# Moving the steps of self attention and of the q/k head within a software-pipelined body

### Which function is being tuned?

```python
for layer in (L0, L1, L2, L3):          # L1: windowed self attention
    h = norm(x)
    q, k, v = split_heads(h @ W_qkv)    # L3: q and k are also rotated
    s = einsum('bqhd,bkhd->bhqk', q, k) * scale
    s = where(mask, s, min)             # L3 only
    x = x + gate * (softmax(s) @ v) @ W_proj
    x = x + gate * cross_attention(norm(x), ctx)
    x = x + gate * mlp(norm(x))
```

### Which lines change?

A outside layer 1 has 33 steps. They stood from 0.05 to 0.835 and stand from 0.095 to 0.856. H has 8 steps. The first stays at 0.45 and the last (v) at 0.9; the six between are drawn together, so that the seventh step, with the last part of the split (L1288), goes from 0.793 to 0.716. Layer 1's A and the second H of the program keep their places.

```diff
@@ places(which, lb, others) @@
     if which == "A":
-        return [-0.01] + spread(n - 1, 0.05, 0.86) if lb[0] == 1 else spread(n, 0.05, 0.86)
+        return [-0.01] + spread(n - 1, 0.05, 0.86) if lb[0] == 1 else spread(n, 0.095, 0.88)
...
     if lb == SEQ[1]:
         return spread(n, -0.2, 0.0)
-    return spread(n - 1, 0.45, 0.85) + [0.9]
+    return spread(n - 1, 0.45, 0.76) + [0.9]
```

### What does the profiler show before the change?

One profiled execution on the slowest core, in us unless ns is written; L12 is line 12 of the kernel. 1 busy time (PEld: TensorE's weight loads), 2 busy tenths in 40 slices (PEclk: granted clock), 3 DMA queues, 4 the chain that ended last, 5 costly groups with the idle time before them and its releaser, 6 DMA issues.

```text
span 1777.3 us, 26361 instructions
## 1 busy us (share of the span) xinstructions
PE 1468.6 (83%) x9534; PEld 613.5 (35%) x9534; DVE 1190.8 (67%) x4062; ACT 787.9 (44%) x954; POOL 317.0 (18%) x397
## 2 busy tenths in 40 slices
PE   4877889898878687777887786998989899899976
PEld 3112233333445454343332332323233243333343
DVE  5977777543348788897689775767777585764141
ACT  0053446564235353332554553555535455456513
POOL 2001111112121414112212101121211212101020
PEclk9577899898899897886878898898989899899988
DMA  6202020000000002001000202020010201000000
GB/s 225 54 3 56 1 56 1 3 1 1 10 1 30 1 1 55 1 1 49 8 1 23 67 1 62 1 56 2 11 47 1 56 1 44 13 1 9 7 7 6
DMA packets 23528, 43.22 MB, mean 24 GB/s; under 512 B 5915, under 2 KB 16219, under 8 KB 23016
## 3 DMA queue, kind: packets, MB, share of 16 engines
q1 hardware_dynamic: 22824, 36.43, 7.4%
q10 hardware_dynamic: 576, 5.11, 0.7%
HBM read 30.44 MB, written 11.08 MB: 23 GB/s over the span
## 4 chain that ended last, share of the span: by engine, by line
PE 45%; DVE 28%; ACT 8%; issue 7%; DMA 5%; SPq 5%; POOL 2%; another core or an unknown queue 0%; DVEq 0%; POOLq 0%; ACTq 0%
PE ps L866 8%; DVE mx L1656 7%; PE ps L846 4%; PE ps L1031 3%; SPq L577 3%; PE ps L1044 3%; PE ps L754 3%; PE ps L955 3%; PE ps L913 3%; PE ps L854 3%; ACT ptc L1213 2%; DVE ps L1653 2%; ACT pt L1119 2%; DVE cmx L1678 2%; PE ps L880 2%
## 5 line engine op out<-in xcount | busy, mean ns | idle before, releaser
L1119 ACT ACTIVATE pt<-ps 128x1024 f32<-128x1024 f32 x384 | 385.2, 1023 | 414.7 <-PE ps L846 255.1
L1656 DVE TENSOR_REDUCE mx<-ps 128x1 f32<-128x512 f32 x512 | 322.9, 680 | 105.3 <-PE ps L754 104.6
L754 PE MATMUL ps<-kstack,qstack 48*128 48x512 bf16 x768 | 231.1, 441 | 67.7 <-DVE mx L1656 42.6
L1653 DVE CUSTOM_DVE_ANT_0 ps<-ps,smask 128x512 f32<-128x512 f32 x256 | 171.4, 714 | 82.4 <-PE ps L754 82.1
L866 PE MATMUL ps<-pt,vs 128*18 128x512 f32 x1536 | 218.5, 643 | 2.2 <-ACT pt L1119 2.2
L846 PE MATMUL ps<-qstack,kstack 51*128 51x512 bf16 x768 | 170.1, 419 | 50.2 <-DMA qstack<-m_parts 29.9
L754 PEld LDWEIGHTS ps<-kstack,qstack 48*128 48x128 bf16 x768 | 52.6, 96 | 289.8 <-issue 120.4
L1678 DVE TENSOR_REDUCE cmx<-ps 128x8 f32<-128x616 f32 x96 | 76.2, 796 | 84.8 <-PE ps L913 43.4
L955 PE MATMUL ps<-e,kwide 64*77 64x512 f32 x384 | 94.9, 609 | 3.7 <-ACT ptc L1213 2.5
L1031 PE MATMUL ps<-gact,w 128*128 128x512 f32 x160 | 87.3, 673 | 9.8 <-DVE wmx L1678 3.2
L846 PEld LDWEIGHTS ps<-qstack,kstack 51*128 51x128 bf16 x768 | 38.1, 95 | 162.2 <-issue 50.0
(11 more groups left out here) (253 smaller groups left out, 2385.2 us busy)
## 6 DMA issues: line engine op xcount, KB each, us to landing
qk_parts<-split SPq DMA_DIRECT2D x72, 128.0 KB, 2.4
qstack<-qk_parts SPq DMA_DIRECT2D x48, 96.0 KB
kstack<-qk_parts SPq DMA_DIRECT2D x48, 96.0 KB
qstack<-qk_parts SPq DMA_DIRECT2D x48, 64.0 KB
kstack<-qk_parts SPq DMA_DIRECT2D x48, 64.0 KB
w<-in_w ACTq DMA_DIRECT2D x1, 1856.0 KB, 10.2
w<-in_w ACTq DMA_DIRECT2D x1, 1728.0 KB, 14.1
qstack<-qk_parts SPq DMA_DIRECT2D x48, 32.0 KB
```

Of the source, the lines that this page charges most:

```text
L754: pe.matmul(take(*key)[:, :], qstack[r:r + STACK_Q, j * N + t * P:j * N + (t + 1) * P], kstack[r:r + STACK_Q, j * N:(j + 1) * N], start=Tr ...
L1119: act.activation(pt[:, o_p:o_p + 2 * N], bank_of(*key)[:, :], ACT.Exp, scale=SCALE)\
L1653: dve.tensor_tensor_reduce(bank[:, :], bank[:, :], smask[:, t * N:(t + 1) * N], 1.0, TAKEN, ALU.add, ALU.max, m1).then_inc(*emptied(*key))
L1656: dve.tensor_reduce(m1, bank[:, :], AX_X, ALU.max).then_inc(*emptied(*key))
```

### What were the times without the change?

| | |
|---|---|
| time, median of 3 | 1767.63 us (1766.15 to 1769.77) |
| the profiled execution, own time | 1779.24 us |
| its span | 1777.3 us |
| PE busy | 1468.6 us (83%) |
| DVE busy | 1190.8 us (67%) |
| ACT busy | 787.9 us (44%) |
| chain that ended last | PE 45%, DVE 28%, ACT 8%, issue 7%, DMA 5%, SPq 5% |
| granted clock of TensorE, mean | 0.87 |
| one body of layer 3 (L854 first in the chain of waits at 1305.95 and 1412.20 us) | 106.3 us |
| PE busy in 1112 to 1201 us, 1201 to 1290, 1290 to 1379 | 81.8, 80.1, 80.5 of 89 us |

### What was predicted before the run?

TensorE, nearly full, was taken to lose time at body seams waiting for SyncE's queue: 29.9 us for maxima plus 12.1 for stacks, 42.0 together. With 40% as net gain, 1767.6 - 17 = 1751 us, range 1734 to 1770.

### Faster or slower?

The changed kernel took 1798.12 us, the median of 6 runs (1793.65 to 1799.28), against 1770.85 us for the kernel before in 6 runs. The medians are 27.3 us apart. The profiled execution took 1799.2 us, its span is 1797.4 us, 20.1 us more than before; by either figure the changed kernel is slower.

The account below looks back on a forecast made before the run.

Parts of the forecast that it names:

- The queue as the bound of the seam: Layer 3 seam: SyncE's chain of split, stack loads and maxima holds TensorE 1.80 us ahead of Y, 3.02 us ahead of A.
- One seam taken for all: The layer 3 seam stood for the span's waits: 29.9 us for maxima in 11 seams, 12.1 us for stacks in 6.
- How far A's end moves: Layer 3 seam: A's end moves back 2.3 us to about 1393.7, so stack loads leave 3.4 us ahead of 1397.07.
- the wait for the stacks: TensorE's wait ahead of Y, 1.80 us at the layer 3 seam, 12.1 us over the span; said to be covered.
- The wait for the maxima: TensorE's wait ahead of A, 3.02 us at the layer 3 seam, 29.9 us over the span; said to be covered.
- The 40% taken as net: 17 us of the 42.0 us of waits taken as gain, since A leaves the body's head and its steps come closer later.
- The strongest way to the other side: A packed into 0.76 of the body, head dry: 4 us in each of 12 bodies, 1774 us; chance of slower 0.13.

### Why was the prediction wrong?

The main cause of the loss is that A, the self attention, now ends later in the body. Its last step releases the loads of the next stacks of q and k, so these loads left later than before at the seams where they had been early, and TensorE waits for them at all eight seams. (H's split is that of q and k into bf16 parts, Y are the score maxima, R is the projection and the cross attention; R's first step marks the start of a body.) With A's end put back alone the ratio to the kernel before fell from 1.0122 to 1.0023 (1781.33 us). With H's split sooner and A untouched it was 0.9883 (1754.72 us), and with A's late end added to that alone it was 1.0188 (1809.18 us). A's late start added alone gave 1.0023, so it costs too, but less. The two costs don't add up: 3.1% and 1.4% apart, 2.4% together. Once A's end is late, starting it late as well adds no cost (1.0188 and 1.0122, with intervals that overlap). The table gives TensorE's waits and state in the profiled executions (idle is span less busy time of TensorE).

| kernel | time ratio | waits for stacks | for maxima | idle of TensorE | granted clock |
|---|---|---|---|---|---|
| before | 1 | 12.1 us | 29.9 us | 308.7 us | 0.870 |
| H's split sooner | 0.9883 | 0 | 18.6 | 295.1 | 0.874 |
| H sooner, A's start later | 1.0023 | 0 | 3.9 | 317.5 | 0.877 |
| H sooner, A's end later | 1.0188 | 10.8 | 29.6 | 330.0 | 0.866 |
| the whole change | 1.0122 | 11.2 | 3.6 | 319.6 | 0.863 |

**The queue as the bound of the seam.** The prediction said that SyncE's queue (split, stack loads, maxima) holds TensorE twice at a seam of layer 3, and that the split was what started it. For that seam this was right, and the run with H's split moved alone shows it: the waits for the stacks vanish and the three bodies with A of batches 0 to 2 of layer 3 fall from 315.6 to 299.4 us.

**One seam taken for all.** The prediction let that one seam stand for all, and this step failed. At some seams A's end was already what the loads waited for. This is one of layer 2 in the kernel before, where they leave behind A's last values matmul and 9.7 us ahead of R's first step (L997):

```profile
1075.05 1.05 PE L866 MATMUL ps<-pt,vs 128*18 128x512 f32 x8 [0.22 <-ACT pt L1119]
...
1076.15 2.25 SPq L577 DMA_DIRECT2D qstack<-qk_parts  x6
...
1085.88 0.94 PE L997 MATMUL ps<-w,condB 128*128 128x128 f32 x6
```

This is how far ahead of R's first step the stack loads leave (us), at the eight seams where both the A and the H concerned are moved, read in the same way from the five traces and named by that R (layer, batch):

| kernel | 0,0 | 0,1 | 2,0 | 2,1 | 2,2 | 2,3 | 3,0 | 3,1 |
|---|---|---|---|---|---|---|---|---|
| before | 3.7 | 9.3 | 6.9 | 9.7 | 4.4 | 3.5 | 4.4 | 4.4 |
| H's split sooner | 7.4 | 9.5 | 7.1 | 9.7 | 9.7 | 9.7 | 10.0 | 10.0 |
| H sooner, A's start later | 6.4 | 9.5 | 7.1 | 9.7 | 9.7 | 9.7 | 10.0 | 10.0 |
| H sooner, A's end later | 5.2 | 5.3 | 5.3 | 5.3 | 5.3 | 5.3 | 5.3 | 5.3 |
| the whole change | 5.2 | 5.3 | 5.3 | 5.3 | 5.3 | 5.3 | 5.3 | 5.3 |

At three seams (0,1; 2,0; 2,1) H's earlier split alone moves the loads by some 0.2 us or less: A's end already stood in the way there. At these three the change sent the loads out later than before (9.3, 6.9 and 9.7 to 5.3), and at the other five it gained 0.9 to 1.8 us instead of the 3.7 to 6.2 us of H's move alone. TensorE waited for the stacks at none of those three seams before, and at all eight after.

**How far A's end moves.** The prediction did say that the loads would then wait for A's end, and they do: they leave 0.1 us behind A's last values matmul (1416.32 and 1416.39 us). But it took A's move of 0.021 of a body for 2.3 us, and so had the loads leave 3.4 us sooner. This step failed as well. Seen from R's first step of the next body, A's end moved from 10.0 to 5.4 us ahead of it, 4.7 us, and the loads went out 0.9 us sooner (4.4 and 5.3 us ahead). Positions order the steps; they are not times. Between A's old last position (0.835) and the new one (0.856) stand one step of Y (0.845) and one of the cross attention (0.846), and these two now run first. So the wait for the stacks, said to be covered, is 11.2 us against 12.1. Most of what H's move had opened, A's end shut again.

**The wait for the maxima.** Said to be covered, and it nearly is: 29.9 to 3.6 us. But the gain of this was not there. A began 10.7 us behind R's first step instead of 10.1, so the seam was no shorter: steps of other streams that had run behind A's first ones now ran ahead of them. With H's split moved alone A began 5.5 us behind that step. The row by stretches of the kernel before for the 10.5 us behind R's first step (start:end, us, then busy time of PE, PEld, DVE, ACT, POOL, granted clock, DMA share, GB/s):

```profile
1401.50:1412.00 10.50, 5.25 (x30) 2.59 (x28) 6.42 (x21) 0.60 (x1) 3.85 (x6) 0.67 0.42 100
```

and that of the changed kernel:

```profile
1421.70:1432.20 10.50, 7.51 (x38) 4.26 (x34) 8.56 (x29) 0.60 (x1) 4.15 (x6) 0.67 0.37 88
```

TensorE is busy 7.51 us instead of 5.25, and the granted clock is 0.67 in both, a mean of its two levels of 1.2 and 2.4 GHz: two thirds of either stretch are at the low level.

**The 40% taken as net.** The prediction took 17 us of 42.0 as gain. This net was a guess. What it named as an offset (nothing to fill the waits of the others at the head, A's steps closer together later) was the right mechanism, mis-sized: the waits of the transposes (L880) for the values of the cross attention went from 1.2 to 12.7 us, those of A's scores (L846) for the maxima of the cross attention from 6.2 to 15.1, and those of the cross attention's scores (L913) for A's exponentials came new with 12.5, 32.9 us more in all. L913 waits 6.2 us less for those maxima (8.1 to 1.9), which leaves 26.7 us. With A's end put back the three are 12.3, 10.1 and 12.6 us, with A's start put back instead 1.1, 13.3 and 6.7: the first comes with the late start, the other two with either move. This eats the 26.3 us saved on the wait for A's rows of maxima.

**The strongest way to the other side.** It was priced at 1774 us with a guessed 4 us for each of 12 bodies. The direction was this one; the measured cost of A's whole move, from the run with H's split moved alone (0.9883) to the whole change (1.0122), is 2.4%, some 42 us, or 3.5 us for each of the 12 bodies. That the guess lies so near is luck: it was meant for the dry head of the body, and the larger part of the cost is A's end. What was wrong in that sum is the 42 us set against it: H's move, the real source of gain, was worth 1.2% or 21 us.

**The clock.** The prediction left it out. In the three bodies of layer 2 the kernel lost 22.9 us, 13.6 of them as busy time for the same matmuls, at a granted clock of 0.85 instead of 0.91. Over the whole span the granted clock went from 0.870 to 0.863, and this is no chance of one profile: the six executions of the changed kernel have 0.862 to 0.866, the 32 of the kernel before that ran beside the experiments 0.869 to 0.883. For the profiled executions it makes some 462 us at the low level before and 492 after (twice one minus the clock, times the span). The trace shows 9.2 us more busy time of TensorE (1477.8 against 1468.6), and 10.9 us more idle time. The Trainium skill ("TensorE: Matmul & The Clock Gate", Terms) puts the penalty at about the throttled time times one minus the granted share. For 30 us more at half the clock that would be an estimate of 15 us. The trace agrees in sign, and its 9.2 us lie below that estimate; the measured figure decides. At the seam above the granted clock is 0.67 where TensorE is half idle and 0.67 as well where it is busy for 7.51 of 10.5 us. How much of the 9.2 us follows from which wait was not isolated.

### What carries over to other kernels?

A position in a static interleaving is a rank, not a time: before a stream's end is moved, look in the timeline at what stands behind it and which transfer or buffer its last step releases. When two conditions release the same queue, relaxing one helps only while the other stays, and which of them is the later one has to be read at every seam, not at one; test the parts of such a change alone, as here one part was worth -1.2% and the other +2.4%. A wait that vanishes from the list is no gain until the stage behind it has become shorter.

### What did the runs show of the hardware?

In this case the clock moved one body by 6 us with the order of the instructions unchanged. With A of layer 2 put back and with H moved alone, the body with R of batch 0 of layer 2 has the same instructions in the same order on every compute engine, and nearly the same waits (3.1 and 3.3 us for the maxima, 2.5 and 2.5 us for `gact`), as has the body ahead of it (135.9 us in both). Yet it took 109.5 us and 103.0 us. The rows by stretches, first with A of layer 2 put back:

```profile
984.50:1094.00 109.50, 93.83 (x544) 34.07 (x540) 72.60 (x153) 58.24 (x60) 14.29 (x20) 0.89 0.14 40
```

and with H moved alone:

```profile
983.60:1086.60 103.00, 86.77 (x543) 32.27 (x540) 72.33 (x153) 58.24 (x60) 14.30 (x20) 0.97 0.15 43
```

The 6.5 us are TensorE's busy time (93.83 and 86.77), with a granted clock of 0.89 and 0.97. A single profile thus places a loss in one body no better than to some 6 us, and only the repeated times carry the comparison. With A moved alone the profiled execution took 1794.53 us, the other three 1810 to 1812.
